# Two inverse DFTs that stand inside the first FFN product, moved later by one PSUM bank

**Trace summary.** One profiled execution on the slowest core, in us unless ns is written; L12 is line 12 of the kernel. 1 busy time (PEld: TensorE's weight loads), 2 busy tenths in 40 slices (PEclk: granted clock), 3 DMA queues, 4 the chain that ended last, 5 costly groups with the idle time before them and its releaser, 6 DMA issues.

```text
span 1493.7 us, 24798 instructions; the slowest of 8 cores (1481.8 to 1493.7 us)
## 1 busy us (share of the span) xinstructions
PE 1286.4 (86%) x8592; PEld 831.2 (56%) x8592; DVE 1018.7 (68%) x1418; ACT 690.8 (46%) x1308; POOL 52.6 (4%) x91
## 2 busy tenths in 40 slices
PE   2879888986443779999999999999999999999976
PEld 1445545553222467657667567576576675665732
DVE  6477768568587346776776766767767767667663
ACT  6445646433454356436345354364363453543600
POOL 3300101000000000000000000000000000000000
PEclk9989999998555889999999999999999999999988
DMA  8976755875674470121121121121211211211202
GB/s 200 210 198 185 195 167 168 162 212 189 225 272 144 146 257 15 36 79 63 45 93 44 57 86 53 62 84 36 81 59 48 92 44 57 86 52 49 72 23 83
DMA packets 49032, 165.21 MB, mean 111 GB/s; under 512 B 6413, under 2 KB 8526, under 8 KB 44814
## 3 DMA queue, kind: packets, MB, share of 16 engines
q1 hardware_dynamic: 37214, 136.11, 28.3%
q0 software_dynamic: 11696, 27.53, 8.8%
HBM read 132.94 MB, written 42.21 MB: 117 GB/s over the span
## 4 chain that ended last, share of the span: by engine, by line
PE 56%; DVE 13%; DVEq 9%; DMA 8%; ACT 6%; issue 5%; SPq 1%; POOL 0%; another core or an unknown queue 0%; ACTq 0%; POOLq 0%
PE psB L911 28%; PE psA L893 16%; DMA gow<-gwT 3%; PE psA L752 2%; PE psB L781 2%; ACT h_t L1474 2%; DMA hg_s<-Hg 2%; ACT ab_t L1485 1%; DVEq L1113 1%; DVE wq L1013 1%; PE psB L928 1%; DVEq L1194 1%; DVEq L1106 1%; DVE th_t L1104 1%; PE psA L781 1%
## 5 line engine op out<-in xcount | busy, mean ns | idle before, releaser
L893 PE MATMUL psA<-xqT_t,WfcT 128*128 128x256 bf16 x4096 | 460.9, 275 | 7.7 <-ACT xqT_t L1464 5.0
L893 PEld LDWEIGHTS psA<-xqT_t,WfcT 128*128 128x128 bf16 x4096 | 403.6, 99 | 67.1 <-issue 8.4
L911 PE MATMUL psB<-WpjT,hq_t 128*128 128x512 bf16 x1920 | 421.7, 379 | 0.0
L1474 ACT ACTIVATE h_t<-psA,bfc_t 128x256 f32<-128x256 f32 x512 | 215.0, 473 | 215.1 <-PE psA L893 207.3
L911 PEld LDWEIGHTS psB<-WpjT,hq_t 128*128 128x128 bf16 x1920 | 186.7, 98 | 216.7
L1061 DVE TENSOR_TENSOR acc_t<-acc_t,ab_t 128x512 bf16<-128x512 bf16 x224 | 95.3, 426 | 170.0 <-ACT ab_t L1485 155.5
L1083 DVE TENSOR_TENSOR hq_t<-h_t,rsb_t 128x2048 int16<-128x2048 f32 x64 | 146.5, 2289 | 63.0 <-PE psB L911 60.6
L1485 ACT ACTIVATE ab_t<-h_t 128x512 bf16<-128x512 f32 x256 | 160.3, 633 | 5.4 <-DVE acc_t L1061 5.4
L1490 ACT ACTIVATE xa_t<-xa_t,nmr_t,rstd_t 128x1024 f32<-128x1024 f32 x32 | 39.6, 1238 | 127.8 <-DMA xa_t<-x 127.8
L1464 ACT CAST xqT_t<-psA 128x512 bf16<-128x512 f32 x56 | 30.1, 589 | 122.2 <-PE psA L873 122.2
L1087 DVE TENSOR_TENSOR hq_t<-hq_t,scb_t 128x2048 bf16<-128x2048 int16 x64 | 78.4, 1225 | 6.3 <-issue 0.4
(11 more groups left out here) (148 smaller groups left out, 1338.6 us busy)
## 6 DMA issues: line engine op xcount, KB each, us to landing
xt<-x SPq DMA_DIRECT2D x32, 512.0 KB, 8.0
wst<-wfcP SPq DMA_DIRECT2D x16, 1024.0 KB, 10.3
wst<-wpjP SPq DMA_DIRECT2D x16, 1024.0 KB, 6.7
xa_t<-x SPq DMA_DIRECT2D x32, 512.0 KB, 3.5
x_t<-x SPq DMA_DIRECT2D x32, 512.0 KB, 3.6
out<-x_t SPq DMA_DIRECT2D x32, 512.0 KB, 2.6
wfc_s<-wq SPq DMA_DIRECT2D x16, 512.0 KB, 8.6
wpj_s<-wq SPq DMA_DIRECT2D x16, 512.0 KB, 5.8
```

Source lines behind the costliest of these rows:

```text
L893: last = e.matmul(psA.ap()[:, 512 * (q % 4) + TT * r: 512 * (q % 4) + TT * r + TT], WfcT.ap()[:, 1024 * t + 128 * s:1024 * t + 128 * s + 128],
L911: last = e.matmul(bankB(2 * a + nh), hq_t.ap()[:, TT * t + 128 * a:TT * t + 128 * a + 128], wp4[:, 8 * nh:8 * nh + 8, t, :], start=(t == 0 ...
L1474: last = e.activation(h_t.ap()[:, TT * t:TT * t + TT], psA.ap()[:, 512 * (q % 4) + TT * r: 512 * (q % 4) + TT * r + TT], AF.Gelu, bias=bfc ...
```

**Timings so far.**

- median of 3 times (lowest to highest): 1518.58 us (1490.27 to 1673.47)
- profiled execution: span of the slowest core: 1493.7 us (eight cores: 1481.8 to 1493.7)
- TensorE busy, VectorE busy, ScalarE busy: 1286.4, 1018.7, 690.8 us
- from 900 to 1100 us: TensorE busy, granted clock: 196.10 of 200 us, 1.00
- steady FFN tile, start of one first product to the next: 58.78 us (1320.98 to 1379.76)
- in that view, tile at 1026.74: second product starts: 1057.00 us
- same tile: the second dve_v starts, and takes: 1053.99 us, 1.28 us

**Computes.**

```python
xn = _layernorm(x)                            # x: 8 x 4096 x 1024, one sequence per core
# s: in chunks of 64 tokens: rfft; attention over the low frequencies,
#    causal conv + gelu + pointwise product over the high ones, gated; irfft
Y = jnp.fft.irfft(Y_hat, n=C, axis=2)
# ffn, 1024 -> 4096 -> 1024, both operands quantized in blocks of 32
h = lowprec_linear(xn, w_fc, b_fc, M_BITS_FC, BLOCK_K)
h = jax.nn.gelu(h, approximate=False)
y = lowprec_linear(h, w_proj, b_proj, M_BITS_PROJ, BLOCK_K)
x = x + s * _silu(y)
```

**Modification.** In the first product of tiles 2 to 15 the two inverse DFTs stand ahead of groups 5 and 12, where before they stood ahead of groups 4 and 11. Nothing else is different: the same instructions, the same waits, the same buffers, and VectorE's and ScalarE's programs as they were.

```diff
-            if i >= 2 and q in (4, 11):
-                pe_irfft(e, 2 * i - 4 + q // 11)
+            if i >= 2 and q in (5, 12):
+                pe_irfft(e, 2 * i - 4 + q // 12)
             for r in range(2):
                 t = 2 * q + r
                 for s in range(8):
```

**Estimate beforehand.** TensorE was taken as the bound in the FFN tiles: removing 1.45 us of waits in each of 14 tiles saves 20 us, 1490 - 20 = 1470, put a little higher at 1472 us, range 1464 to 1500.

**Effect.** The kernel now needs 1.2% less time.

The kernel with the change takes 1471.6 us (median of 4 times, 1469.67 to 1473.31). Against the kernel before the ratio is 0.9876, with a 95% interval of 0.9863 to 0.9888: on 1490 us that is 18.5 us less, 16.7 to 20.4 by the interval. The profiled execution spans 1471.7 us on its slowest core, 22.0 less than that of before. The times of the kernel before run from 1490.18 to 1673.47 us (median of 4: 1504.42); the ratio leaves disturbed executions out, so it and not the two medians tells the size.

What follows compares the result with a forecast made beforehand.

Steps and rivals of the forecast that it cites:

- TensorE is the bound there: In the FFN tiles TensorE's matmuls follow one another at full clock, idle only ahead of the two inverse DFTs, 16.4 us in total.
- the sum, 0.68 + 0.77 us a tile: Ahead of the two inverse DFTs, waits of 0.52 and 0.61 us plus lost overlap cost about 1.45 us a tile.
- 0.16 us on each: At each inverse DFT's wait, the 0.16 us by which a following matmul run overlaps the one before is lost too.
- kept 2 us back for these: Forecast set a little above 1470 us, at 1472, for what the frames around the FFN may give back.
- 2.6 us of room: VectorE's first reader starts only at 1038.75; the later inverse DFT, ending at about 1036.1, leaves it room.
- the strongest way to a slower kernel: Later inverse DFT delays VectorE's reader; late psB reads hold the second product 2 us in 14 tiles: net loss 8 us, about 1498.

**Why the prediction was right.**

The main cause of the measured gain: in each of 14 tiles of the FFN, TensorE stopped twice, ahead of the two inverse DFTs, for 1.45 us together, while everything else on it followed without a gap. Each time it waited for VectorE's multiply into th_t (line 1104), which frees the half of psB that the inverse DFT writes. One group of matmuls (1.75 us) put ahead of each is enough for VectorE to be done. The tile went from 58.78 to 57.33 us, the 14 tiles from 823.5 to 802.6 us on every core, and the kernel to 0.9876 of its time (0.9863 to 0.9888).

**TensorE is the bound there, so a wait removed on it comes out in full.** It held: in 730 us of FFN tiles its busy time went from 716.12 to all of the 730.00, at a granted clock of 1.00, the 2.4 GHz level, before and after. The gain did not come back as a lower clock, nor as a new wait in the second product.

**The two waits are separate.** This was taken for granted in the sum, 0.68 + 0.77 us a tile, and held but for a little. With only the first inverse DFT moved the kernel had 0.9935 of its time, with only the second 0.994, and the product is 0.9875. With the first moved, the second wait stayed, at 0.71 us instead of 0.77. Each of the two kernels took 11.1 us less over the 14 tiles, and the one with both moved 20.9, so 1.3 us are counted in both gains. The reason lies in what each hangs on: the first multiply into th_t is counted from the end of the second product, the second one from group 7 of the first product, behind which ScalarE makes its tanh; both end 1.2 us ahead of the moved inverse DFT.

**It is the wait and not the place.** With the inverse DFTs left where they were, and the first multiply brought forward by 2.4 us (from 7.5 to 5.1 us after the tile's start), the first wait was gone as well and the kernel had 0.993 of its time; the 14 tiles took 9.7 us less, against 14 x 0.68 = 9.5. For the second inverse DFT this was not tried; that its place does not matter is taken over from the first.

**A stop costs more than the idle time of its row.** The sum put 0.16 us on each, for the overlap with the matmul before it. Four groups, the wait and the inverse DFT took 8.10 us, and 7.42 where nothing waited: 0.68, where the row shows 0.52 us idle. The idle time of all 28 waits is 16.4 us; with 28 x 0.16 = 4.5 it makes 20.9, and that is what lies between the same points of the two traces. The way it goes agrees with the Trainium skill, "TensorE: Matmul & The Clock Gate", the section on what each phase of a matmul is for: the array's draining of one matmul is hidden under the start of the next only while they follow one another. How much of the 0.16 us is draining these traces do not show, since the ends of matmuls in them are modelled.

**The size.** 20 us were forecast and 18.5 measured (16.7 to 20.4), so the sum lies at the upper end of the interval. For the 14 tiles alone it was 0.6 us too small (20.3 against 20.9), as it took one tile for all and a few wait longer. The profiled pair shows 22.0, of which 1.1 is from the stages before and behind the tiles. The forecast, 1472 us, kept 2 us back for these, and no row gave that number; that it came within 0.4 us of 1471.6 is luck: timed again later, the unchanged kernel before took 1492.67 us at the lowest instead of 1490.18.

**What was off: the reader's time was taken as fixed.** The forecast compared the later inverse DFT with the start of the VectorE instruction that reads its result (line 1111) in the old tile, 12.0 us after the tile's start, and saw 2.6 us of room. But that start hangs on group 4 (the fifth, as they are counted from 0), which the change lets go ahead of the inverse DFT (the forecast saw this for the second reader only): the reader came at 10.9 us, and the room was 1.6. It was enough, so the result did not suffer.

**What was off: the strongest way to a slower kernel was sized far too large.** It let the late inverse DFT hold the second product by 2 us a tile. In the change nothing was held. With both inverse DFTs two groups later still, the second reader did start 2.1 us later, but the second product only 0.21 us. The kernel took 0.9864 of the time (0.9846 to 0.9882), not to be told from the change, and its 14 tiles 3.0 us more than there. The reason is that 1.8 us of room stood between the last read of psB and the second product, and that VectorE made up 0.35 us on the way.

**What to carry to other kernels.**

Where a saturated engine works in program order, look in its timeline for the short repeated waits in front of a side job, and put one more block of independent work ahead of each: a wait shown as 0.52 us was worth 0.68, with the lost overlap, times its count. Count the room on both sides from the start of the tile in the new order, since whatever hangs on the block that now goes first comes sooner too. A delay handed to the other engine costs only what goes beyond the room of its last reader: readers 2.1 us late cost the bound engine 0.2.

**What the runs showed of the hardware.**

With all eight cores in dense matmuls the granted clock was 1.00 over 730 us of FFN tiles, on every core of all six profiled executions, also when the last idle time was gone. "TensorE: Matmul & The Clock Gate" of the Trainium skill, in its section on the clock gate, tells of a limiter that takes a die to 13/16 of the clock once three of its cores run dense matmuls. These 730 us do not show it in any of the six executions, so for them the measurement decides; the executions without a profile have no clock by stage. Sixteen matmuls of 256 columns took 1.745 us in the profile after (seven groups in 12.22), 109 ns each.
